# Moving GpSimd's second scaling to another place in a software-pipelined step

## The edit

In the steps behind step 34 GpSimd no longer scales z2 of group t - 1 right after it is normalized. It does so one step later, at the start of the step, after a wait for that step's column sums. `gain1`, which ran behind `gain2`, now comes first, and it gets a wait of its own for the normalization of z2, which `gain2` had before it. For t = 46 there are no column sums, and so no wait. `gain2` of group 45 stands behind the loop; from group 46 on the places are the old ones.

```diff
@@ def step(t, own, masks=False, piece=None, ends=False):
                 if piece is not None:
                     late_low_half(piece)
+                if ends and t > LAST + 2:
+                    if there(t + 2):
+                        eng.wait_ge(si_ready, t + 3)
+                    if there(t - 2) and t < STEPS:
+                        gain2(t - 2, layer(t - 2))
                 if there(t + 1):
                     root(var1_ready, rstd1_ready, ve1, rstd1, t + 1)
                     drop(t + 1)
@@
                 if there(t - 1):
                     root(var2_ready, rstd2_ready, ve2, rstd2, t - 1)
                 if ends:
-                    if there(t - 1):
+                    if t == STEPS:
                         gain2(t - 1, layer(t - 1))
                     if there(t + 1):
+                        eng.wait_ge(z2_ready, t)
                         gain1(t + 1, layer(t + 1), 1 - own)
                     root3(t - 2)
@@ behind the loop over the steps up to STEPS - 2
+            gain2(STEPS - 3, L - 1)
             enter(STEPS - 3, 1)
             root(var2_ready, rstd2_ready, ve2, rstd2, STEPS - 2)
```

## What the kernel has to compute

```python
for l in range(3):
    scores = leaky(si[:, :, None] + sj[:, None, :] + attn_b[l])   # si, sj = x @ attn_w halves
    attn = softmax(where(mask, scores, -inf))
    h = layernorm(x + attn @ x, g1[l], beta1[l])
    ff = gelu(h @ W1[l] + b1[l]) @ W2[l] + b2[l]
    x = layernorm(h + ff, g2[l], beta2[l])
# then: x = layernorm(x_in + x), and the networks behind it
```

## Where the time went without the edit

| what | value |
|---|---|
| time, median of 3 runs | 1754.77 us (1753.91 to 1755.98) |
| the profiled execution: its own time, and its span | 1759.19 us, 1757.0 us |
| PE busy | 1633.0 us (93%) |
| DVE busy | 1500.2 us (85%) |
| ACT busy | 1272.1 us (72%) |
| POOL busy | 947.8 us (54%) |
| chain that ended last | PE 56%, DVE 16%, ACT 14%, issue 6%, POOL 5% |
| mean granted TensorE clock | 0.978 |

### Profiler output for the unedited kernel

The page is one execution under the profiler, slowest core; times in us unless marked ns, Lnnn a source line. Parts: engine busy times, 40 slices in busy tenths (PEclk is TensorE's granted clock), DMA queues, the critical chain, the costliest instruction groups (busy, mean ns, idle before and its releaser), DMA issues.

```text
span 1757.0 us, 34833 instructions
## 1 busy us (share of the span) xinstructions
PE 1633.0 (93%) x10748; PEld 1185.7 (67%) x10748; DVE 1500.2 (85%) x4559; ACT 1272.1 (72%) x2753; POOL 947.8 (54%) x746
## 2 busy tenths in 40 slices
PE   2999999999999999999999998997879999999895
PEld 2677666777776767767676666665566777777773
DVE  4788888898889888898889899898778999989973
ACT  2878887877777777877777777784647777777674
POOL 3366666654555545554566675775454545445332
PEclk8999999999999999999999999998989999999997
DMA  8200100010000000000100000000100011011001
GB/s 284 84 26 30 37 25 6 6 36 0 0 0 0 0 0 0 0 0 0 45 13 26 13 25 18 20 26 12 37 13 1 19 37 37 19 37 32 18 25 36
DMA packets 49751, 45.90 MB, mean 26 GB/s; under 512 B 2433, under 2 KB 48177, under 8 KB 49649
## 3 DMA queue, kind: packets, MB, share of 16 engines
q1 hardware_dynamic: 48384, 41.87, 7.9%
q0 software_dynamic: 400, 1.97, 0.3%
q10 hardware_dynamic: 864, 0.81, 0.2%
HBM read 36.25 MB, written 8.39 MB: 25 GB/s over the span
## 4 chain that ended last, share of the span: by engine, by line
PE 56%; DVE 16%; ACT 14%; issue 6%; POOL 5%; SPq 1%; DVEq 1%; DMA 0%; ACTq 0%; POOLq 0%
PE bank L1015 20%; PE bank L1028 18%; DVE junk L1353 4%; PE bank L1089 3%; PE bank L1125 3%; ACT bank L755 2%; ACT gt L753 2%; PE bank L975 2%; DVE z L1397 2%; PE bank L1003 2%; PE bank L1079 2%; POOL xin L625 2%; DVE gt L1416 2%; PE bank L1099 2%; DVE aw L1499 1%
## 5 line engine op out<-in xcount | busy, mean ns | idle before, releaser
L1028 PE MATMUL bank<-w2h,gt 128*128 (+1 forms) x3072 | 566.5, 273 | 0.0
L1015 PE MATMUL bank<-ht,w1h 128*128 128x512 f16 x1536 | 462.0, 383 | 39.9 <-DVE gt L1416 39.0
L753 ACT ACTIVATE gt<-bank,b1c 128x512 f16<-128x512 f32 x384 | 263.6, 687 | 254.2 <-PE bank L1015 252.4
L1028 PE MATMUL bank<-w2l,gt 128*128 (+1 forms) x1536 | 419.3, 273 | 0.0
L1028 PEld LDWEIGHTS bank<-w2h,gt 128*128 128x128 f16 x3072 | 300.9, 98 | 55.4
L1416 DVE TENSOR_TENSOR gt<-bank,gt 128x512 f16<-128x512 f32 x384 | 259.6, 685 | 91.1 <-ACT bank L755 91.0
L478 POOL TENSOR_TENSOR rstd<-ve,half 128x4 f32<-128x4 f32 x96 | 100.5, 1047 | 388.2 <-DVE ve L1387 312.2
L1015 PE MATMUL bank<-ht,w1l 128*128 128x512 f16 x768 | 294.1, 383 | 0.0
L755 ACT ACTIVATE bank<-bank,b1c 128x512 f32<-128x512 f32 x384 | 252.9, 659 | 0.0
L1015 PEld LDWEIGHTS bank<-ht,w1h 128*128 (+1 forms) x1536 | 146.7, 98 | 153.3 <-DVE gt L1416 31.8
L1028 PEld LDWEIGHTS bank<-w2l,gt 128*128 128x128 f16 x1536 | 150.3, 98 | 43.6 <-issue 0.3
(11 more groups left out here) (202 smaller groups left out, 3415.4 us busy)
## 6 DMA issues: line engine op xcount, KB each, us to landing
xs<-in_x SPq DMA_DIRECT2D x16, 512.0 KB, 4.7
xin<-in_x SPq DMA_DIRECT2D x16, 512.0 KB, 3.9
out<-xin SPq DMA_DIRECT2D x16, 512.0 KB, 3.2
adji<-in_adj SPq DMA_DIRECT2D x28, 256.0 KB, 3.7
xin<-in_L_gnn_W SPq DMA_DIRECT2D x8, 512.0 KB, 4.0
gt<-in_L_gnn_W SPq DMA_DIRECT2D x2, 1024.0 KB, 10.9
z<-in_adj SPq DMA_DIRECT2D x4, 256.0 KB, 10.4
aw<-in_L_gnn_attn_w ACTq DMA_DIRECT2D x1, 512.0 KB, 7.7
```

The lines of the kernel that those rows point to most:

```text
L753: eng.activation(gt[:, 0, m, :], hid[HID[m]][:, :], ACT.Gelu, scale=1.0 / WS, bias=b1c[:, l, m:m + 1]).then_inc(gh_done, 1)
L1015: ins = eng.matmul(hid[HID[m]][:, :], w[:, l, k, m * 128:(m + 1) * 128], ht[own][:, a, k, :], start=(n == 0), stop=(n == 3 * KD - 1))
L1028: ins = eng.matmul(pair(ff, g), gt[:, a, k, g * N:(g + 1) * N], w[:, l, k, :], start=(k == 0 and a == 0 and w is w2h and g % 2 == 0), stop ...
```

## Expected

The prediction took VectorE and the loops through it as the bound in the last layer's steps; 70% of 20 us saved, 14 us, less 10 us of losses gave 4 us: 1750.8 us, range 1745.5 to 1755.5.

## Measured

Faster: a run takes 1.4% less time than it did.

| | before | after |
|---|---|---|
| time, median | 1754.34 us (4 runs) | 1729.60 us (1729.52 to 1729.92, 4 runs) |
| ratio, 95% interval | | 0.9858 (0.9841 to 0.9875) |
| profiled execution: its own time, span | 1759.19 us, 1757.0 us | 1729.54 us, 1727.7 us |
| VectorE busy | 1500.2 us | 1486.3 us |

The kernel is 24.7 us faster (1.4%); the predicted range reached down to 1745.5 us. The profiled execution of before was 4.9 us slower than its median, so the two spans differ by 29.3 us, more than the medians do.

The account below looks back on a forecast made before the run.

Parts of the forecast that it names:

- What bounds the kernel there: Last layer's steps: VectorE and loops through it bound; TensorE waits 28.0 us for VectorE's low halves between 1000 and 1260 us.
- The mechanism: VectorE instructions with all operands in SBUF stand during GpSimd's two-operand pass (2.01 us instead of 0.41); PSUM readers do not.
- First column sums: First column sums on VectorE, no longer standing behind GpSimd's pass: about 5.8 us saved.
- Label compares of step 44: Eight label compares on VectorE in step 44, 5.62 us before: 3.7 us saved.
- Set-up pieces: VectorE's set-up pieces, one taking 2.52 us instead of 0.43: about 7 us saved.
- Sums of step 45: Two VectorE sums of step 45 that took 2.20 and 2.56 us: 3.7 us saved.
- The small variance instruction: gain2 may hold up VectorE's small variance instruction 0.35 us in each of nine steps: 3 us lost.
- The next network's sums in step 45: gain2 meets the front's sums, placed by the forecast in step 46, which waits for no column sums: 3.5 us lost.
- The selection ahead of step 47: At the start of step 47, gain2 and the entering addition meet the selection and eight sums: 3.7 us lost.
- of the gains I count 70%: Only 70% of 20 us saved counts, 14 us, since TensorE and ScalarE bound parts of these steps; losses count fully.
- The last two steps: Steps 45 and 46 with the selection: net loss about 4.6 us, 7.2 lost against 2.6 kept of step 45's sums.
- The way to the other side: Last two steps' collisions cost double and savings are idle time moved: 1757.5 us; chance of slower 0.10.

Follow-up runs that it names:

- the two padded kernels: Kernel after plus 70 additional VectorE products in steps 35 to 45: at step starts, 1750.36 us; where the standstill had been, 1755.53 us.
- the padding in place: Kernel after plus 70 additional VectorE products put where the standstill had been, not at step starts: 1755.53 us, ratio to before 1.0004.

## Looking back

### Why the direction was right and the size wrong

The prediction was 1750.8 us, a gain of 4 us: 14 us of gains less 10 us of losses. The measured gain is 24.7 us. The main cause of it is the standstill of VectorE behind GpSimd's passes in steps 34 to 44: the traces show it fall by a net 14.2 us there (26.9 to 12.7), and the steps shorten by 22.5 us. With the scalings only exchanged and nothing deferred, the kernel stayed at 1752.3 us; with the deferral but no wait for the column sums it took 1776.4 us; with gain1 not waiting for z2's normalization 1784.5 us; with 14 us of plain VectorE work put where the standstill had been, these steps got 19.3 of the 22.5 us longer again. So neither the order nor the deferral alone is the gain, but where GpSimd's passes fall against VectorE's stream.

- **What bounds the kernel there.** Said: VectorE and the loops through it. Right. TensorE's waits for VectorE's low halves over these steps fell from 28.0 to 9.6 us.
- **The mechanism.** Said: a VectorE instruction with all operands in SBUF stands while a two-operand pass of GpSimd runs, and one that reads PSUM does not. Right in all kernels for sums, products and compares: 2.00 us with GpSimd's pass over it, 0.41 us without, twice 2.56 us when two passes meet the sums. Too wide as it was said: `bn_stats` and the maximum search, also with operands in SBUF, kept their 0.43 and 0.28 us under the same passes. The Trainium skill (SBUF — State Buffer, Who interferes with whom) says that the two engines share a port pair as an exclusive lock, and that an instruction of VectorE with two SBUF inputs contends with one of GpSimd that reads SBUF. The sums agree with it; some with one tensor input stood as well (label compares 2.4 us instead of 0.28, normalizations of z2 2.4 to 2.5 us instead of 0.41).
- **The standstill saved, by terms.** First column sums: said 5.8 us, measured 5.7 (6.7 down to 1.0). Label compares of step 44: said 3.7, measured 3.9. Set-up pieces (work that prepares the next networks): said about 7, measured 10.6; the products of step 36 (2.8 us of standstill) had been overlooked. So had 2.1 us of label compares in step 46 (6.97 to 4.83 us). Sums of step 45: said 3.7, measured 3.7 (of two standing pairs one came free).
- **The standstill added, by terms.** The small variance instruction: said 0.35 us a step, measured 0.3 to 0.4 in eleven steps. The next network's sums in step 45, met by the moved gain2: said 3.5, measured 3.7. The selection ahead of step 47: said 3.7, measured 3.4. All right, and their price too: with both collisions waited away the kernel was 5.8 us faster than the changed one. Overlooked: the variance of z2 stands 7.6 us instead of 5.2, 2.4 us more.
- **The failed step: "of the gains I count 70%".** This is the main error. The net standstill was right within a third (said 20 us less 10.2; measured 14.2 us less in steps 34 to 44 and 1.2 us more in 45 and 46, 13.0 us), but not what it is worth. The steps gained 22.5 us from a net 14.2 us, 1.6 us for one; set against the kernel with the scalings only exchanged (297.2 us for these steps, the same standstill as before) it is 1.5 for one. In three steps most of the surplus is seen: step 35 got 4.1 us shorter for 2.4 us of standstill, step 40 4.0 us for 1.9, step 44 5.0 us for 3.2. They are those in which the granted clock was 0.94 before and is 1.00 after; in steps 38 and 39, at full clock in both kernels, 2.1 and 1.9 us of standstill gave 2.5 and 2.1 us. In the three steps with the lower clock a standstill was paid twice, as the wait and then as slower products. By TensorE's busy time the second part is 4.8 us over the eleven steps (278.6 to 273.8 us), of 8.3 us of surplus. One step shows it by itself: with the scalings exchanged step 35 had the idle time of TensorE (2.8 us) and the busy time of VectorE that it had before, but full clock, and took 27.3 us instead of 28.6. How the other 3.5 us come about is not settled.
- **What the clock followed.** The Trainium skill (TensorE: Matmul & The Clock Gate, Part 1) says that the clock is set by how busy the array has lately been. The rows here agree in the main, 0.94 in a step with 3.5 us of TensorE's idle time (gain1 not waiting) and 1.00 in the regular steps without one. They give no rule for a single step: in step 45 of the kernel after, 5.2 us of idle time went by at 1.00, and the step behind it had 0.90.
- **The last two steps.** Said: a net loss of about 4.6 us there (7.2 lost, 2.6 kept of step 45's sums). In the profiles they are 3.3 us shorter, 67.4 to 64.1 us, with 1.2 us more of standstill. That this is a gain of the change is not shown: with the scalings only exchanged, and the standstill of before, they took 64.6 us, and the profiled execution of before was 4.9 us slower than its median. Step 45 has 7.6 us of standstill before and after, as its sums changed which four stand, and yet it took 33.9 us before and 29.3 us after: the granted clock over it was 0.90 and then 1.00, and VectorE's idle time in it fell from 5.2 to 0.8 us (with the scalings exchanged: 32.3 us, 0.95, 3.7 us). Step 46 is 1.3 us longer. Whether the better state of the steps ahead carries over into step 45 was not tested alone.
- **The way to the other side** (the collisions of the last steps cost double and the savings are idle time moved, 1757.5 us) did not come: the collisions cost 6.7 us for 7.1 us of standstill, not double, and the savings were worth more than their length, not nothing.

### What to carry to other kernels

When VectorE and GpSimd both work from SBUF, list which VectorE instructions fall under GpSimd's passes and place the pass, by a wait if need be, over those that the trace shows to keep their time, here all that read PSUM, `bn_stats` and the maximum search; that placement alone was worth 25 us, and the same deferral without the wait cost 22 us. Where TensorE waits in the same loop, the price of a standstill can be nothing, its length, or more: it depends on what stands behind it in the stream (4 us ahead of two low halves cost 5 us a step, 1 us ahead of an idle moment nothing). Look at the ends of the pipeline as well, since a rule that fits each regular step made two new collisions of 7.1 us where the steps change.

### What the runs showed of the hardware

- A small or one-tensor instruction can stand too. A `tensor_scalar` of 128 x 3 elements took 0.53 us instead of 0.17, and four of 128 x 256 with both scalars per partition took 5.42 us instead of 1.38, although free they take what the sums take (0.41 us each, 0.35 us apart). `bn_stats`, the maximum search and everything that read PSUM kept their times under the same passes.
- Either engine can hold the other, also in networks that the change does not touch. In an ordinary later step of the kernel after, GpSimd's pass came (1429.36) while VectorE's twelve label compares ran back to back; it waited for the last of them (3.65 us instead of 2.4), and they took 2.51 us. In one later step, the third from the end, the pass (1616.57) got in between two compares; one compare stood behind this pass and one behind the next, and the twelve took 6.83 us:

```profile
1429.36 3.65 POOL L631 TENSOR_TENSOR aw<-aw,w2l 128x1024 f32<-128x1024 f32 x1 [3.75 <-ACT w2l L825]
...
1616.57 2.38 POOL L631 TENSOR_TENSOR aw<-aw,w2l 128x1024 f32<-128x1024 f32 x1 [3.40 <-ACT w2l L825]
```

```profile
1428.29 2.51 DVE L1516 TENSOR_SCALAR mask<-w1l 128x512 bf16<-128x512 bf16 x12
...
1615.86 6.83 DVE L1516 TENSOR_SCALAR mask<-w1l 128x512 bf16<-128x512 bf16 x12
```

  From these compares to the next step's it is 26.7 us in the first case and 30.8 us in the second. Each kernel without padding has one step of the second kind, in the same place. In the two padded kernels two steps in the middle fell that way instead (31.5 and 32.6 us with the padding in place), which is most of the 5.8 and 8.2 us that they lost behind the steps they were meant to change. A few microseconds of a comparison can so come from a place far from the edit, and only the table of step lengths tells.
